# Tap loads of a two-layer convolution kernel: one transfer per strip and tile pair, a ring of three pairs, and a reordered stage end

## The diff under test

Taps of two neighbouring tiles come in one transfer of 128 partitions per strip (128 transfers instead of 256), the ring for them holds three pairs instead of two, and the `mixed` ring has ten slots instead of twelve. `pair_sums` then lies wholly over the tap ring. In SyncE's loop the y store comes ahead of the taps, one step later than before, and the taps of a step wait for the pooled rows stored in the same step. The additions of the last eight tiles are split between VectorE and GpSimd by row. TensorE's last statistics transpose comes ahead of the attention products of its step, the keep-warm products and VectorE's work between the stages are reordered, and `mean_row` shares the buffer of `vsum`.

```diff
-MRING = 12
-IMRING = 2
+MRING = 10
+IMRING = 3
...
-            return bass.AP(pooled_d.tensor, (k * ROWS + 2 * s) * 2 * SROW, [[SROW, 2 * IM_ROWS], [1, SHIFTS], [1, IMW]])
+            return bass.AP(pooled_d.tensor, (2 * k * ROWS + 2 * s) * 2 * SROW,
+                           [[SROW, 2 * 2 * IM_ROWS], [1, SHIFTS], [1, IMW]])
...
+        def load_taps(eng, pair, half):
+            slot = pair % IMRING
+            if half == 0 and pair >= IMRING:
+                eng.wait_ge(att_done, 2 * (pair - IMRING) + 2)
+            pooled_there(eng, min(2 * pair + 1 + half, TILES - 1))
+            for s in range(2 * half, 2 * half + 2):
+                eng.dma_start(im[:, slot, s, :], taps(pair, s)).then_inc(im_in[slot], 16)
...
-            def load_taps(n, half):
-                slot = im_slot(n)
-                if half == 0 and n // 2 >= IMRING:
-                    sp.wait_ge(att_done, 2 * (n // 2 - IMRING) + 2)
-                pooled_there(sp, min(n + half, TILES - 1))
-                for s in range(2 * half, 2 * half + 2):
-                    sp.dma_start(im[im_lanes(n), slot, s, :], taps(n, s)).then_inc(im_in[slot], 16)
...
-            for step in range(TILES + 1):
-                if step < TILES:
-                    store_pooled(step)
-                if 0 <= step - 2:
-                    load_taps(step - 2, 1)
-                if 0 <= step - 1:
-                    load_taps(step - 1, 0)
+            for step in range(TILES - 2):
+                store_pooled(step)
                 for n in range(STORED):
-                    if paced(LAG_STORE, n) == step:
+                    if paced(LAG_STORE, n) == step - 1:
                         store_y(n)
+                if step >= 1:
+                    load_taps(sp, (step - 1) // 2, (step - 1) % 2)
+                for n in range(TILES - RESIDENT):
                     if paced(LAG_LOAD, n) == step:
                         load_x(n + RESIDENT)
-            load_taps(TILES - 1, 1)
+            store_pooled(TILES - 2)
+            store_pooled(TILES - 1)
+            load_taps(sp, TILES // 2 - 2, 1)
+            load_taps(sp, TILES // 2 - 1, 0)
+            load_taps(sp, TILES // 2 - 1, 1)
...
+                elif n in LATE_ADDS:
+                    wait_y_row(pool, n - 1, 0)
+                    pool.wait_ge(gated, n // 2 * 2 + 1)
+                    pool.tensor_tensor(*y_row_terms(n, 0), ALU.add).then_inc(y_late[0], 1)
...
                     for tile in (n - 1, n):
-                        wait_y(dve, tile - 1)
-                        dve.tensor_tensor(*y_terms(tile), ALU.add).then_inc(y_late, 1)
+                        wait_y_row(dve, tile - 1, 1)
+                        dve.tensor_tensor(*y_row_terms(tile, 1), ALU.add).then_inc(y_late[1], 1)
...
+            dve.wait_ge(par_mm[1], 3)
+            dve.tensor_copy(edges[:, :], ps_pary[:, 2:5:2])
+            chain(dve.tensor_reduce(py[:, 10:11], ps_pary[:, 2:5], AX_X, ALU.add))
+            dve.scalar_tensor_tensor(out=py[:, 9:10], in0=py[:, 10:11], scalar=-1.0, in1=c3b[:, :],
+                                     op0=ALU.mult, op1=ALU.add).then_inc(y_ready, 1)
             for row in range(2):
```

More of the change, by code:

```diff
@@ L194, in build @@
         vsum = sb("vsum", [P, W])
-        mean_row = sb("mean_row", [P, W])
         prod = sb("prod", [P, 2, N])
@@ L211, in build @@
         pair_sums = arena[:, 10 * N:10 * N + VRING * W].rearrange("p (k w) -> p k w", k=VRING)
-        mrow, mrow2 = mean_row[:, :], hsum[:, 0, :]
+        mrow, mrow2 = vsum[:, :], hsum[:, 0, :]
         consts = sem("consts")
@@ L256, in build @@
         y_done = sem("y_done")
-        y_late = sem("y_late")
+        y_late = sems("y_late_row", 2)
         sq_done = sem("sq_done")
@@ L324, in wait_y, with wait_y_row, y_row_terms @@
             if n in LATE_ADDS:
-                eng.wait_ge(y_late, LATE_ADDS.index(n) + 1)
+                for row in range(2):
+                    eng.wait_ge(y_late[row], LATE_ADDS.index(n) + 1)
             else:
                 eng.wait_ge(y_done, pool_adds(n) + 1)
+        def wait_y_row(eng, n, row):
+            if n in LATE_ADDS:
+                eng.wait_ge(y_late[row], LATE_ADDS.index(n) + 1)
+            else:
+                eng.wait_ge(y_done, pool_adds(n) + 1)
+        def y_row_terms(n, row):
+            return [terms[:, row, :, :] for terms in y_terms(n)]
         def y_terms(n):
@@ L660, in _, with keep_warm @@
         def _(pe):
-            def keep_warm(count):
+            def keep_warm(count, width=W):
                 for _ in range(count):
-                    pe.matmul(ps_tr[:, 0, :], ident[:, :], zeros[:, 0:W], start=True, stop=True)
+                    pe.matmul(ps_tr[:, 0, 0:width], ident[:, :], zeros[:, 0:width], start=True, stop=True)
             pe.wait_ge(consts, 16 * SMALL_LOADS)
@@ L687, in mix_half, with stat_rows @@
                                  rows[lanes, r * W:(r + 1) * W], start=part == 1, stop=part == 0)
+            def stat_rows(n):
+                pe.wait_ge(stat_done, n + 1)
+                pe.wait_ge(sumT_done, n + 1)
+                if n >= 1:
+                    pe.wait_ge(statT_done, n)
+                pe.transpose(ps_st, stat[:, n % 2, :], ident[:, :]).then_inc(st_done, 1)
             for step in range(STEPS):
+                if step - LAG_STAT == TILES - 1:
+                    stat_rows(TILES - 1)
                 n = step
@@ L711, in _ @@
                     slot = im_slot(n)
-                    pe.wait_ge(im_in[slot], 128 * (n // 2 // IMRING + 1))
+                    pe.wait_ge(im_in[slot], 64 * (n // 2 // IMRING + 1))
                     if n == 0:
@@ L731, in _ @@
                     last.then_inc(att_done, 1)
[L732 to L740, removed]
+                if 0 <= step - LAG_STAT < TILES - 1:
+                    stat_rows(step - LAG_STAT)
                 n = step
@@ L765, in _ @@
             keep_warm(1)
-            for n in range(TILES - 2, TILES):
-                pe.wait_ge(sq_done, n)
-                keep_warm(2)
+            pe.wait_ge(sq_done, TILES - 2)
+            keep_warm(2)
             pe.wait_ge(agg_ready[1], 1)
             pe.matmul(ps_pary[:, 0:1], group[:, :], py[:, 0:1], start=True, stop=True).then_inc(par_mm[1], 1)
-            keep_warm(2)
+            pe.wait_ge(sq_done, TILES - 1)
+            keep_warm(1)
             pe.wait_ge(agg_ready[1], 2)
             pe.matmul(ps_pary[:, 1:2], group[:, :], py[:, 3:4], start=True, stop=True).then_inc(par_mm[1], 1)
-            keep_warm(2)
+            keep_warm(2, HW2)
             pe.wait_ge(agg_ready[1], 3)
@@ L1052, in _ @@
                     for tile in (n - 1, n):
-                        wait_y(dve, tile - 1)
-                        dve.tensor_tensor(*y_terms(tile), ALU.add).then_inc(y_late, 1)
+                        wait_y_row(dve, tile - 1, 1)
+                        dve.tensor_tensor(*y_row_terms(tile, 1), ALU.add).then_inc(y_late[1], 1)
             chain(dve.tensor_scalar(py[:, 7:8], py[:, 0:1], px[:, 8:9], None, ALU.add))
             chain(dve.tensor_scalar(py[:, 8:9], py[:, 7:8], py[:, 7:8], None, ALU.mult))
-            dve.wait_ge(att_done, TILES - 2)
+            dve.wait_ge(att_done, TILES)
             column_sums(TILES - 4)
+            column_sums(TILES - 3)
             dve.wait_ge(sq_done, TILES)
@@ L1066, in _ @@
             spread(1, chain, py, ps_pary)
-            column_sums(TILES - 3)
-            scale(1, chain, py, ps_pary, 0, lambda: column_sums(TILES - 2))
+            column_sums(TILES - 2)
+            scale(1, chain, py, ps_pary, 0, lambda: column_sums(TILES - 1))
             dve.wait_ge(sums_set, 2 + SUB + 10)
@@ L1071, in _ @@
             dve.sem_inc(agg_ready[1], 1)
-            column_sums(TILES - 1)
             def own_rows(k):
@@ L1094, in _ @@
             column_sums(TILES - 5)
[L1096 to L1101, removed]
             dve.wait_ge(y_ready, 1)
```

## The program it belongs to

```python
# layer 0, on v = groupnorm(x), x: (8, 32, 512, 512) f32
xb = v.reshape(B, C, H//2, 2, W//2, 2)
gate = sigmoid((max(xb, (3, 5)) + mean(xb, (3, 5))) * mlp_w + 2 * mlp_b)
cat = concatenate([(xb * gate[:, :, :, None, :, None]).reshape(v.shape), v], axis=1)
out = conv1x1(cat, conv_w) + conv_b
att = conv7x7(concatenate([max(out, 1), mean(out, 1)], 1), convout_w) + convout_b
y = x + sigmoid(att) * out
# layer 1
result = y + conv3x3(groupnorm(y), weight) + bias
```

## Where the time went without the edit

| | |
|---|---|
| Time, median of 3 runs | 815.23 us (812.68 to 817.61) |
| Profiled execution, its own time | 817.61 us |
| Span of the slowest core | 815.8 us |
| Spans of the eight cores | 793.2 to 815.8 us |
| PE / DVE / ACT / POOL busy | 79% / 71% / 50% / 36% |
| DMA, mean | 206 GB/s |
| DMA busy share, 202 to 300 / 300 to 400 / 400 to 500 us | 0.85 / 0.85 / 0.76 |
| Granted TensorE clock, the same stretches | 0.97 / 0.97 / 0.95 |
| Tap issues | 256 of 129 KB, median 4.0 us to landing |
| SyncE's queue held by unfinished attention, 122 to 532 us | 35.8 us in 21 waits |
| First products of stage 3 (SUMS) / of EVEN | 544.17 us / 547.18 us |

### Its profile

The page is one execution under the profiler, slowest core; times in us unless marked ns, Lnnn a source line. Parts: engine busy times, 40 slices in busy tenths (PEclk is TensorE's granted clock), DMA queues, the critical chain, the costliest instruction groups (busy, mean ns, idle before and its releaser), DMA issues.

```text
span 815.8 us, 22597 instructions; the slowest of 8 cores (793.2 to 815.8 us)
## 1 busy us (share of the span) xinstructions
PE 642.9 (79%) x9420; PEld 262.5 (32%) x9420; DVE 577.9 (71%) x782; ACT 409.4 (50%) x568; POOL 291.6 (36%) x215
## 2 busy tenths in 40 slices
PE   0000097799999988989798999779999999999992
PEld 0000042333333333323333333234443443434441
DVE  5688985799998989789798997773454434434522
ACT  0000014689897978879697988633223222222221
POOL 0002523368886878686858685000000000000000
PEclk9999999999999999999899999899999999999997
DMA  8999960346987988798879773401987978866557
GB/s 255 321 341 317 340 197 6 96 108 184 260 231 217 266 224 238 221 229 223 211 204 273 201 206 94 109 1 33 336 231 251 290 233 289 234 211 155 121 130 167
DMA packets 65584, 168.37 MB, mean 206 GB/s; under 512 B 12352, under 2 KB 16704, under 8 KB 65484
## 3 DMA queue, kind: packets, MB, share of 16 engines
q1 hardware_dynamic: 62940, 164.62, 70.4%
q10 hardware_dynamic: 2544, 2.32, 0.9%
HBM read 108.65 MB, written 58.25 MB: 205 GB/s over the span
## 4 chain that ended last, share of the span: by engine, by line
PE 52%; DMA 21%; DVE 10%; SPq 6%; issue 6%; ACT 4%; DVEq 0%; ACTq 0%
PE ps L800 28%; PE ps L728 8%; DMA xt<-x_dram 7%; DMA pooled_scratch<-sumT 7%; PE ps L686 7%; DMA arena<-pooled_scratch 6%; PE ps L749 3%; PE ps L664 3%; SPq L398 3%; DVE arena L939 2%; PE ps L760 2%; ACT arena L618 2%; SPq L361 2%; DVE arena L1120 1%; DVE arena L1034 1%
## 5 line engine op out<-in xcount | busy, mean ns | idle before, releaser
L538 POOL TENSOR_TENSOR xt<-xt,arena 128x1024 f32<-128x1024 f32 x56 | 159.4, 2846 | 80.4 <-DVE arena L1034 80.3
L728 PE MATMUL ps<-arena,att_s 64*32 64x512 f32 x2048 | 135.3, 641 | 31.9 <-DMA arena<-pooled_scratch 27.9
L800 PE MATMUL ps<-xt,c_in 32*64 32x512 f32 (+1 forms) x2048 | 120.9, 591 | 5.5 <-DVE arena L1120 2.7
L664 PE MATMUL ps<-zeros,ident 128*128 128x512 f32 x52 | 28.4, 691 | 105.2 <-DVE arena L939 102.7
L654 ACT ACTIVATE arena<-ps 128x1024 f32<-128x1024 f32 x32 | 38.0, 1189 | 134.3 <-PE ps L800 133.8
L1034 DVE SCALAR_TENSOR_TENSOR arena<-arena,ps 128x1024 f32<-128x1024 f32 x64 | 77.4, 1212 | 38.8 <-ACT ps L628 38.2
L939 DVE BATCH_NORM_STATS2 arena<-xt 128x6 f32<-128x512 f32 x128 | 80.5, 682 | 22.5 <-DMA xt<-x_dram 22.0
L618 ACT ACTIVATE arena<-ps,px 64x512 f32<-64x512 f32 x128 | 87.4, 683 | 3.3
L1018 DVE TENSOR_REDUCE stat<-ps 128x32 f32<-128x1024 f32 x64 | 77.8, 1216 | 12.7 <-PE ps L749 12.7
L1003 DVE SCALAR_TENSOR_TENSOR prod<-xt,px,ps 128x1024 f32<-128x1024 f32 x64 | 81.1, 1267 | 1.8 <-ACT ps L596 1.8
L800 PE MATMUL ps<-xt,c_next 32*32 32x512 f32 (+1 forms) x2000 | 80.3, 597 | 1.1 <-issue 1.1
(11 more groups left out here) (126 smaller groups left out, 716.8 us busy)
## 6 DMA issues: line engine op xcount, KB each, us to landing
xt<-x_dram SPq DMA_DIRECT2D x103, 512.0 KB, 17.9
arena<-pooled_scratch SPq DMA_DIRECT2D x256, 129.0 KB, 4.0
out_dram<-arena SPq DMA_DIRECT2D x64, 512.0 KB, 7.1
y_scratch<-xt SPq DMA_DIRECT2D x39, 512.0 KB, 7.6
xt<-y_scratch SPq DMA_DIRECT2D x39, 512.0 KB, 7.5
pooled_scratch<-zeros ACTq DMA_DIRECT2D x8, 260.0 KB
pooled_scratch<-statT SPq DMA_DIRECT2D x64, 16.0 KB
pooled_scratch<-sumT SPq DMA_DIRECT2D x64, 16.0 KB
```

The costliest lines, as they stand in the source:

```text
L538: pool.tensor_tensor(*y_terms(n), ALU.add).then_inc(y_done, 1)
L728: last = pe.matmul(att_banks(n)[s * C:(s + 1) * C, tile, :], att_s[lanes, n % 2, part, :], im[lanes, slot, s, part * SHIFTS:part * SHIFTS ...
L800: return pe.matmul(ps[out_lanes, bank, :].rearrange("p (t j) -> p t j", t=2)[:, :, to], weights, operand(kind, tile, 2, row, lanes, at), s ...
```

## On the chip

The kernel now needs 3.4% more time.

| | before | after |
|---|---|---|
| Time, median of all runs | 816.26 us (12 runs) | 842.18 us (12 runs) |
| Ratio, with 95% interval | | 1.0343 (1.0301 to 1.0386), about 28 us more |
| Profiled execution, its own time | 817.61 us | 841.64 us |
| Span of the slowest core | 815.8 us | 839.8 us |
| DMA busy share, 202 to 300 / 300 to 400 / 400 to 500 us | 0.85 / 0.85 / 0.76 | 0.67 / 0.65 / 0.63 |

Medians here stand over all runs and ratios over undisturbed ones; of an experiment without a ratio the undisturbed profiled execution's own time is given, which is one execution. The median rows of the table are worked out from the first and last starts of the lines named, core by core. All that was lost lies in stage 2 (31.6 us on the median core); the two parts behind it gained 2.3 and 2.8 us.

A forecast was written before the change was run, and what follows sets the result against it. SyncE's queue loop was taken to set stage 2's pace at some 6.7 us a step, above 6.0: 35 us more over 50 steps, less 8 and 6 us given back, 21 us more. Forecast 833 us, range 796 to 872.

The forecast's parts named there:

- the loop is 6.7 us a step against 6.0, the landing 4.2: Stage 2, SyncE's queue: landing 4.2 us, taps 1.2, x load, 0.7 and gaps; over 50 steps this adds 35 us.
- half the tap issues, and a third slot that removes the wait for attention: Stage 2, SyncE: halved tap issues save about 1.2 us per step; the third tap slot ends the wait for attention.
- about 8 us come back because taps no longer pass through another round of issues: Stage 2: taps land without another round of issues before them, giving back about 8 us.
- The 21 us summed: Whole kernel: 35 us added, less 8 and 6 us given back, makes 21 us more.
- 3 us in the last taps, with fewer issues in a row: Last taps of stage 2: ten issues in a row before, about 3 us given back.
- 3 us at the stage end, where the EVEN products lose their 1.03 us wait: End of stage 2: two additions halved and the EVEN products' 1.03 us wait gone, 3 us given back.
- the strongest way to a faster kernel: Stage 2: small store lands in 2.5 to 3 us, loop fits in 5.4, about 790 us; faster given 0.34.
- The mixed ring of ten: Stage 2: ten slots cost nothing, since ScalarE squares tile n-10 before it evicts tile n anyway.

## Afterwards

### Why the prediction was right in direction, and where its steps held

Forecast were 833 us (796 to 872) and slower as the likeliest outcome; measured was 842.18 us, ratio 1.0343.

*The main cause.* In each step SyncE stores the pooled rows of a tile, waits until that store has landed, and only then issues taps, x load and the next stores. Its loop is therefore a landing plus the issues that stand outside it: 6.90 us a step in the middle of stage 2 against 6.17 before, where TensorE, waiting for nothing, would need 5.4. With the taps taken one step later and all else as changed, the kernel took 795.6 us and a step 5.62 us; with the same-step wait added to the kernel before, and nothing else, it took 949.0 us. That shows from both sides that the loss needs the wait. It needs a second thing too, a 512 KB transfer issued right ahead of the small stores: with the wait kept and the x load moved behind the stores the kernel took 798.3 us (more below).

*Forecast: the loop is 6.7 us a step against 6.0, the landing 4.2.* Measured 6.90 against 6.17 us, and a landing of 4.27, on the slowest cores. The excess over 47 middle steps is 47 x 0.73 = 34 us, forecast 35. This step held. No row stood behind the 4.2; it was an estimate well below the one example shown (6.72 us), so that it came out within 2% is in part luck. On the median core the steps went from 5.96 to 6.77 us, 38 us in all.

*Forecast: half the tap issues, and a third slot that removes the wait for attention.* The tap issues of a step fell from 2.46 to 1.20 us, and SyncE's wait for unfinished attention from 35.8 us in 21 waits to 0.9 us in three. Both held, but the landing that entered the loop cost more than they saved. With the third slot and the new stage end kept, the taps one step later, but transfers per tile as before, the kernel took 0.9951 times the time of the kernel before.

*Forecast: about 8 us come back because taps no longer pass through another round of issues.* TensorE waits for the taps of a pair of tiles as a whole. Their last issue now stands in SyncE's step 2p+2 for pair p, before in step 2p+3, so SyncE can trail by about a step more before TensorE has to wait. It does trail further: in steps 20 to 56 its stores of the maxima start 8.3 us after their rows are ready, in the kernel before 1.8 us, and the last one starts within about 1 us in both (medians of eight cores). That is some 6.5 us by which SyncE falls behind and which it makes up at the end. On the slowest cores it shows as six last steps of 4.45 instead of 5.59 us, 6.9 us in sum. The size was nearly right, and the trail fits the mechanism, which no run isolates. Another 1.8 us came from the first ten steps.

*Why 842 and not 836.* The 21 us summed would have given 836; 833 was written. On the median core the middle cost 38 us and not 35, the last taps gave nothing and not 3 us, and the stage end gave about 2 us more than forecast (both below). That makes 4 of the 6 us, and 1 us more is that the kernel before has a median of 816.26 us in twelve runs where it had 815.23 in three. The stores' window grew by 405.0 - 379.0 = 26 us on the slowest cores and by 31.6 us on the median core.

*Forecast: 3 us in the last taps, with fewer issues in a row.* This step failed: from the last sums' store to the last attention product it is 13.6 us before and 13.7 after, median of eight cores. The issues did shrink, from ten in 6.27 us to six in 4.73 us. But TensorE still waits 2.74 us for the taps of the last pair but one, where its longest wait before was 3.98 us, and why the stretch kept its length stays open. After:

```profile
544.52 0.52 SPq L410 DMA_DIRECT2D pooled_scratch<-sumT  x1
...
545.08 4.73 SPq L371 DMA_DIRECT2D arena<-pooled_scratch  x6
...
549.82 3.67 PE L757 MATMUL ps<-arena,att_s 64*32 64x512 f32 x64 [2.74 <-DMA arena<-pooled_scratch]
```

*Forecast: 3 us at the stage end, where the EVEN products lose their 1.03 us wait.* The gap between the last attention product and stage 3 fell from 15.2 to 12.9 us, and EVEN (the second row) starts with no wait booked, 2.30 us behind SUMS where it was 3.01:

```profile
570.75 2.60 PE L821 MATMUL ps<-arena,c_in 32*64 32x512 f32 x32
573.05 4.79 PE L821 MATMUL ps<-xt,c_in 32*64 32x512 f32 x64
```

Stage 3 as a whole is 2.8 us shorter; what beyond the EVEN wait shortened it was not taken apart. So the end gave 5.1 us, 2 more than forecast.

*What the prediction did not see.* It blamed the wait alone and did not ask what stands ahead of the store. With the x load moved between the small stores and the wait, the same-step wait stayed and the kernel took 798.3 us: landing 3.83 us, 5.99 us a step. With x earlier still but directly ahead of the small stores again it took 835.5 us, with a y store in that place 848.2 and 836.6 us in two executions. So the loss needs both: a landing waited for in every step, and a 512 KB transfer issued in the serial part right ahead of the store. The outcome that was named as the strongest way to a faster kernel, the store landing in 2.5 to 3 us, did happen in nine of the 47 steps: 2.50 us, those with no x load since the store before.

*The mixed ring of ten.* That it costs nothing was argued from the order of ScalarE's program and not run alone; the kernel with ten slots and the taps one step later, at 795.6 us, shows no sign of a cost.

### What to carry to other kernels

If one in-order queue stores, waits for the landing and reads back, write its loop as landing plus the issues outside the wait, and compare it with the period of the busiest engine: here 6.9 against 5.4 us. Put a step between store and read-back, or put the large transfers behind the small store and ahead of the wait, where their issue is covered and they do not stand directly ahead of it: 795.6 and 798.3 us here, against 842. The Trainium skill, "DMA: Bandwidth & Descriptors", section "Rules for kernel authors", says it for compute: issue early, "wait on its semaphore late"; the 795.6 against 842 us show the same for an issuing queue.

### What the runs showed of the hardware that was not expected

- The landing of a 16 KB store depends on the large transfers that the same queue issued around it more than on the load of the whole: 4.69 us behind an x load, and 2.50 us behind taps with no x load since the store before, in the same kernel at a DMA busy share of only 0.63 to 0.67. Standing directly ahead is only part of it: with the x load moved behind the store, taps stand directly ahead in all 47 steps, and the landing is still 3.83 us.
- A busy DMA is no sign of a DMA bound: the kernel with late taps moved 260 GB/s from 202 to 300 us at a share of 0.83, the changed one 214 GB/s at 0.67, and the kernel with the wait added 159 GB/s at 0.57.
- The granted clock follows the stalls. From 300 to 400 us it is 0.91 in the changed kernel and 1.00 with late taps. Right after the 4.39 us wait shown here the same 32 products take 3.67 instead of 1.95 us. The granted clock is 0.50 over the slow ones and 1.00 over the others, the two levels of 1.2 and 2.4 GHz:

```profile
300.42 1.95 PE L757 MATMUL ps<-arena,att_s 64*32 64x512 f32 x32
310.29 3.67 PE L757 MATMUL ps<-arena,att_s 64*32 64x512 f32 x32 [4.39 <-DMA arena<-pooled_scratch]
```
